# Expert rows in blocks of 128 and 64 instead of blocks of 128, and even halves, in a mixture-of-experts layer on one core

## The edit

Each half has 16 tiles. An expert's rows are cut into blocks of 64; pairs of them form blocks of 128 as long as the half's 96 places for such blocks last, and the rest go to 128 blocks of 64. Both kinds are handled in groups of 512 rows: 24 groups of four 128-row blocks and 16 groups of eight 64-row blocks per half, alternating, 80 groups in all. In a group of 64-row blocks every 128 turned rows meet two experts' weights, one for each 64 rows: 48 gate and up matmuls with 64 columns instead of 24 with 128, and 16 down matmuls instead of 8, where the second expert's is made first for all 128 rows and the first's then overwrites the upper 64. The fetch of such a group is eight transfers of 64 rows instead of four of 128. The table, the places and the keys that recover the weights get more steps for the two kinds; the number of row buffers goes from 25 to 23. The diff, cut to its core:

```diff
-HALF = (14, 18)
+HALF = (16, 16)
-TILES = tuple(-(-(8 * n + E - 1) // GT) * GT for n in HALF)
-NGG = sum(TILES) // GT
-NROW = 25
+SUB = P // 2
+NPAIRED = (16 * HT - E) // 2
+NSINGLE = -(-(16 * HT + E - 1 - 2 * NPAIRED) // (2 * GT)) * 2 * GT
+NGA, NGB = NPAIRED // GT, NSINGLE // (2 * GT)
+NG = NGA + NGB
+NGG = NHALF * NG
+ORDER = sorted([(0, n) for n in range(NGA)] + [(1, n) for n in range(NGB)], key=lambda kn: (kn[1] + 0.5) / (NGA, NGB)[kn[0]])
+NROW = 23
...
         def group_at(g):
-            return int(g >= NG), (g - NG if g >= NG else g) * GT
+            kind, n = ORDER[g % NG]
+            return g // NG, kind, NPAIRED * kind + GT * (1 + kind) * n, GT * (1 + kind)
+        def fetched(g):
+            return 16 * sum(group_at(i)[3] for i in range(g % 4, g + 1, 4))
...
             def fetch(g):
                 v = rows(g)
+                h, kind, a, n = group_at(g)
                 for q in range(GT):
                     if g >= 2 and q % 2 == 0:
                         sp.wait_ge(R_["tp"], NT + 2 * (g - 2) + q // 2 + 1)
-                    sp.dma_start(RAW[g % 2][:, q, :], xs[group_at(g)[0]][bass.ds(v[q], P), :]).then_inc(d_xr[g % 4], 16)
+                    if kind == 0:
+                        sp.dma_start(RAW[g % 2][:, q, :], xs[h][bass.ds(v[q], P), :]).then_inc(d_xr[g % 4], 16)
+                    else:
+                        for s in range(2):
+                            sp.dma_start(RAW[g % 2][s * SUB:(s + 1) * SUB, q, :], xs[h][bass.ds(v[2 * q + s], SUB), :]).then_inc(d_xr[g % 4], 16)
...
-                if g == NG + 4:
-                    sp.wait_ge(M["key8"], NT // 2)
+                if g == NG + 6:
...
             def own_places(h):
-                own = P1[:, FROM[h]:FROM[h + 1], :]
-                dve.scalar_tensor_tensor(own, OFF[:, h:h + 1, :].to_broadcast([P, HALF[h], E]), float(P), own, ALU.mult, ALU.add).then_inc(M["ix"], 1)
+                for n in range(2):
+                    own, k = P1[:, FROM[h] + 8 * n:FROM[h] + 8 * n + 8, :], 8 * h + 4 * n
...
+                    dve.scalar_tensor_tensor(own, OFF[:, h:h + 1, :].to_broadcast([P, 8, E]), float(P), own, ALU.mult, ALU.add).then_inc(M["ix"], 1)
...
+                    dve.scalar_tensor_tensor(LATER, TEND[:, h:h + 1, :].to_broadcast([P, 8, E]), float(P), own, ALU.mult, ALU.is_lt).then_inc(M["ix"], 1)
...
+                    dve.tensor_tensor(LATER, LATER, DELTA[:, h:h + 1, :].to_broadcast([P, 8, E]), ALU.mult).then_inc(M["ix"], 1)
...
+                    dve.scalar_tensor_tensor(own, LATER, float(P), own, ALU.mult, ALU.add).then_inc(M["ix"], 1)
...
             def gate_up(g, q, v):
-                wx = RW[:, bass.ds(v[q], 1), :].rearrange("p a w -> p (a w)")
-                split(gub[j][:, q * P:(q + 1) * P], lambda a, w, k: wx[:, w * SW + k * P:w * SW + (k + 1) * P],
-                      lambda a, w, k: XTP[j][:, q, a * KT + k, :]).then_inc(M["gu"], 1)
+                parts = len(v) // GT
+                for s in range(parts):
+                    part = slice(s * P // parts, (s + 1) * P // parts)
+                    wx = RW[:, bass.ds(v[parts * q + s], 1), :].rearrange("p a w -> p (a w)")
+                    mm = split(gub[j][:, q * P + part.start:q * P + part.stop], lambda a, w, k: wx[:, w * SW + k * P:w * SW + (k + 1) * P],
+                               lambda a, w, k: XTP[j][:, q, a * KT + k, part])
+                mm.then_inc(M["gu"], 1)
...
             def down(g, v):
-                    wx = RW[:, bass.ds(v[q], 1), KT * P:SW].rearrange("p a w -> p (a w)")
-                    o = yb[j][q // 2][:, q % 2, :]
-                    pe.matmul(o, IH[j][:, q, :], wx, start=True, stop=False)
-                    mm = pe.matmul(o, IL[j][:, q, :], wx, start=False, stop=True)
+                    parts = len(v) // GT
+                    wx = [RW[:, bass.ds(v[parts * q + s], 1), KT * P:SW].rearrange("p a w -> p (a w)") for s in range(parts)]
+                    for s in reversed(range(parts)):
+                        part = slice(0, (s + 1) * P // parts)
+                        o = yb[j][q // 2][part, q % 2, :]
+                        pe.matmul(o, IH[j][:, q, part], wx[s], start=True, stop=False)
+                        mm = pe.matmul(o, IL[j][:, q, part], wx[s], start=False, stop=True)
                 mm.then_inc(M["dn"], 1)
```

More of the change, by code:

```diff
@@ L115, in route_table @@
     put("ident", np.eye(P))
-    put("eid", np.broadcast_to(np.arange(E)[None, :] + 0.25, (P, E)))
+    put("eid", np.broadcast_to((np.arange(E)[None, :] + 0.25) / E, (P, E)))
     put("base", np.broadcast_to(np.arange(E)[None, :] * (RS // P) + 1, (P, E)))
@@ L126, in tile_columns @@
     at, out = 0, {}
-    for name, width in (("tix", TMAX), ("t128", TMAX), ("thr", HX), ("ebase", 1)):
+    for name, width in (("tix", TMAX), ("t128", TMAX), ("thr", 2 * HT), ("ebase", 1)):
         out[name] = (at, at + width)
@@ L139, in put @@
         t[:, a:z] = block
-    put("tix", np.arange(TMAX)[None, :])
-    put("t128", np.arange(TMAX)[None, :] * P + P)
-    put("thr", np.arange(HX)[None, :] * P)
+    paired, single = np.arange(NPAIRED), np.arange(NSINGLE)
+    put("tix", np.concatenate([paired, single])[None, :])
+    put("t128", np.concatenate([paired * P + P, single * SUB + P])[None, :])
+    put("thr", np.arange(2 * HT)[None, :] * SUB)
     put("ebase", np.minimum(np.arange(P), E - 1)[:, None] * RS + P)
@@ L287, in flamingo_block @@
     spare = arena[:, last_at - XW // 2:last_at].bitcast(F16)
-    ROW = [kept16[:, XW * n:XW * (n + 1)] for n in range(7)] + [carve([XW], F16) for _ in range(NROW - 18)]
-    ROW += [kept16[:, XW * n:XW * (n + 1)] for n in range(7, 15)] + [spare]
-    ROW += [arena[:, last_at - XW // 2 - NHALF * E - XW // 2 * n:last_at - XW // 2 - NHALF * E - XW // 2 * (n - 1)].bitcast(F16) for n in (2, 1)]
+    ROW = [kept16[:, XW * n:XW * (n + 1)] for n in range(9)] + [carve([XW], F16) for _ in range(NROW - 16)]
+    ROW += [kept16[:, XW * n:XW * (n + 1)] for n in range(9, 15)] + [spare]
     at_row = kept.bitcast(I32)[:, 15 * XW // 2:15 * XW // 2 + NT * 8].rearrange("p (t k) -> p t k", k=8)
@@ L298, in flamingo_block @@
     WU = KDS[:, :, :].rearrange("p a b -> p (a b)").rearrange("p (t e) -> p t e", e=E)
-    off_at = last_at - XW // 2 - NHALF * E
-    OFF = arena[:, off_at:off_at + NHALF * E].rearrange("p (h e) -> p h e", h=NHALF)
+    off_at = last_at - XW // 2 - 3 * NHALF * E
+    OFF, TEND, DELTA = (arena[:, off_at + n * NHALF * E:off_at + (n + 1) * NHALF * E].rearrange("p (h e) -> p h e", h=NHALF) for n in range(3))
     MK, SUM = ([carve([E], F16) for _ in range(2)] for _ in range(2))
@@ L308, in flamingo_block @@
     shared = carve([H])
-    cnt, ntw, endc, offc = (carve([NHALF]) for _ in range(4))
-    GTC, ntf, ntf128, padf, AT = carve([NHALF, HX]), carve([NHALF], F16), carve([NHALF], F16), carve([NHALF], F16), carve([NHALF, TMAX], F16)
+    cnt, ntw, npr, endc, offc, take, rest, gend, gstart = (carve([NHALF]) for _ in range(9))
+    GTC, AT = carve([NHALF, 2 * HT]), carve([NHALF, TMAX], F16)
+    nprf, takef, takef128, restf, restf64, half_rest, padf, padb = (carve([NHALF], F16) for _ in range(8))
     AB, OH = carve([NHALF, TMAX], F16), carve([NHALF, TMAX], F16)
@@ L331, in flamingo_block @@
     bias_part, one16 = EB[0:1].rearrange("p a e -> p (a e)").bitcast(BF16), FS[:, 14:15].bitcast(BF16)[:, 0:1]
-    assert used[0] <= off_at - XW, used[0]
+    assert used[0] <= off_at, used[0]
     xs = [nc.dram_tensor(f"xs{h}", (XROWS, XW), F16, kind="Internal").ap() for h in range(NHALF)]
-    ys = [nc.dram_tensor(f"ys{h}", (TILES[h] * P, H), F32, kind="Internal").ap() for h in range(NHALF)]
+    ys = [nc.dram_tensor(f"ys{h}", (NG * GT * P, H), F32, kind="Internal").ap() for h in range(NHALF)]
     used[0] = 0
@@ L482, in flamingo_block @@
         FILLS = 16 * NHALF * (NPAIR - 1)
-        IX_DONE = NHALF + NT + 1
+        IX_OWN = 8 * NHALF
+        IX_DONE = IX_OWN + NT + 1
         ADDS = 8
@@ L582, in rows @@
             def rows(g):
[L583 to L584 removed]
+                h, kind, a, n = group_at(g)
+                _, v = nc.values_load_multi_w_load_instructions(TAB[0:1, h, 1, a:a + n], engines=[sp.engine], min_val=0, max_val=XROWS - P,
                                                                 skip_runtime_bounds_check_because="the table's rows all lie inside")
@@ L1307, in _ @@
             dve.wait_ge(R_["table"], NHALF)
+            dve.tensor_reduce(npr[0:E], GTC[0:E].rearrange("p h (n two) -> p h n two", two=2)[:, :, :, 1], AX.X, ALU.add).then_inc(R_["table"], 1)
             dve.tensor_reduce(ntw[0:E], GTC[0:E], AX.X, ALU.add).then_inc(R_["table"], 1)
             dve.wait_ge(R_["table"], NHALF + 1)
-            dve.tensor_copy(ntf[0:E], ntw[0:E]).then_inc(R_["table"], 1)
-            dve.tensor_scalar(ntf128[0:E], ntw[0:E], float(P), None, ALU.mult).then_inc(R_["table"], 1)
@@ L1312, in _ @@
-            dve.scalar_tensor_tensor(padf[0:E], ntw[0:E], float(P), cnt[0:E], ALU.mult, ALU.subtract).then_inc(R_["table"], 1)
```

(95 more changed lines are left out.)

64 lines of the change are left out of this document (34 added, 30 removed).

## The program it belongs to

```python
logits = x @ gate_w.T                                  # x: 4096 x 256
topv, topi = jax.lax.top_k(logits, 8)
rw = softmax(topv)
W = zeros((N, 64)).at[arange(N)[:, None], topi].set(rw)
gu = einsum('nh,eih->nei', x, gu_w)                    # 128 = gate and up, 64 each
inter = silu(gu[..., :64]) * gu[..., 64:]
out = einsum('nei,ehi->nh', inter * W[:, :, None], dp_w)
out = out + sigmoid(x @ sh_gate1_w.T) * shared_expert(x)
```

## Baseline

| what | value |
|---|---|
| median of 3 runs | 1602.88 us (1598.15 to 1604.52) |
| the profiled execution, and its span | 1597.88 us, 1596.1 us |
| TensorE busy (matmuls; weight loads) | 945.0 us, 59%; 663.5 us, 42% |
| VectorE busy | 1054.3 us, 66% |
| ScalarE busy | 699.4 us, 44% |
| GpSimd busy | 706.1 us, 44% |
| granted TensorE clock, mean (1 is full speed) | 0.778 |
| DMA moved | 221.50 MB, 139 GB/s on the mean |

### Its profile

How to read it: one execution, slowest core, us unless ns; L and a number is a source line. 1 busy time by engine, 2 the same in 40 slices (tenths; PEclk the granted TensorE clock), 3 DMA queues, 4 the chain that set the end, 5 groups by cost and what they waited for, 6 DMA issues and landing times. The chain is left out here.

```text
span 1596.1 us, 31315 instructions
## 1 busy us (share of the span) xinstructions
PE 945.0 (59%) x9394; PEld 663.5 (42%) x9394; DVE 1054.3 (66%) x2645; ACT 699.4 (44%) x1370; POOL 706.1 (44%) x800
## 2 busy tenths in 40 slices
PE   5799742101111216888846666776577677767676
PEld 3455421101111116777735555655355445532233
DVE  6799874302232326999926766667578776859898
ACT  5699742101111205666624443445344444551764
POOL 4467655775666570000151333341578676327000
PEclk9899955555555558999969778789678888989977
DMA  5977612222222236888856767676822232100011
GB/s 165 250 227 225 193 66 73 92 105 71 89 86 86 79 115 197 269 259 260 256 161 217 227 208 217 196 226 194 195 82 78 80 88 78 35 1 0 14 40 53
DMA packets 198114, 221.50 MB, mean 139 GB/s; under 512 B 44957, under 2 KB 176862, under 8 KB 197726
## 3 DMA queue, kind: packets, MB, share of 16 engines
q1 hardware_dynamic: 173406, 152.72, 31.6%
q0 software_dynamic: 24576, 67.14, 13.5%
HBM read 114.66 MB, written 105.12 MB: 138 GB/s over the span
## 5 line engine op out<-in xcount | busy, mean ns | idle before, releaser
L1745 PE MATMUL bank<-arena,region 128*128 128x128 f16 x2496 | 245.7, 238 | 45.9 <-issue 33.5
L767 POOL DMA_INDIRECT xs<-V x176 | 170.5, 969 | 92.6 <-issue 47.0
L1745 PEld LDWEIGHTS bank<-arena,region 128*128 (+1 forms) x2496 | 184.2, 107 | 63.8 <-issue 56.5
L1819 PE MATMUL bank<-arena 128*128 128x128 f16 x1536 | 165.3, 232 | 59.8 <-DMA arena<-xs 40.6
L1745 PE MATMUL bank<-arena 128*128 128x65 f16 x192 | 16.4, 243 | 244.6 <-ACT arena L881 155.4
L1076 DVE TENSOR_REDUCE arena<-bank 128x8 f32<-128x512 f32 x192 | 123.6, 683 | 43.5 <-remote 26.0
L1471 DVE COPY arena<-bank 128x1024 f16<-128x1024 f16 x96 | 65.4, 681 | 127.3 <-remote 92.1
L929 ACT COPY arena<-bank 128x1024 f16<-128x1024 f16 x96 | 96.7, 1007 | 107.6 <-PE bank L1819 56.0
L1819 PEld LDWEIGHTS bank<-arena 128*128 128x128 f16 x1536 | 111.8, 105 | 68.8 <-DMA arena<-xs 44.7
L814 ACT ACTIVATE arena<-bank 128x512 f32<-128x512 f32 x192 | 108.1, 604 | 59.9 <-PE bank L1629 41.2
L744 POOL DMA_INDIRECT arena<-ys,idx x88 | 88.0, 1000 | 100.1 <-DVE x L1453 71.8
(11 more groups left out here) (232 smaller groups left out, 2505.6 us busy)
## 6 DMA issues: line engine op xcount, KB each, us to landing
arena<-xs SPq DMA_DIRECT2D x384, 128.0 KB
ys<-arena SPq DMA_DIRECT2D x96, 512.0 KB
xs<-idx SPq DMA_DIRECT2D x52, 256.0 KB, 3.1
arena<-in_wpairs SPq DMA_DIRECT2D x32, 256.0 KB, 2.9
arena<-in_wpairs SPq DMA_DIRECT2D x64, 128.0 KB, 3.2
out<-arena SPq DMA_DIRECT2D x16, 256.0 KB, 2.2
xs<-idx SPq DMA_DIRECT2D x8, 384.0 KB, 3.5
xs<-V POOLq DMA_INDIRECT x176
```

The source lines that it names most:

```text
L767: pool.indirect_dma_start(xs[half_of(t)], bass.IndirectOffsetOnAxis(ap=at_row[:, t, n % 8:n % 8 + 1], axis=0), ROW[t % NROW], None).then_i ...
L1745: mm = pe.matmul(o, lhs(a, w, k), rhs(a, w, k), start=(n == 0), stop=(n == 3 * KT - 1))
L1819: mm = pe.transpose(tpm[q // 2][:, q % 2, m, :], RAW[g % 2][:, q, m * P:(m + 1) * P], rcv("ident"))
```

## A guess before measuring

VectorE was taken to bound the first stage before and TensorE after, with no engine above 66% in the second. The terms +35 - 45 + 6 - 15 = -19 us gave 1583 us, range 1548 to 1620.

## On the chip

The kernel now needs 1.2% more time.

The changed kernel takes 1625.88 us (median of 9 runs, 1613.74 to 1629.62) against 1603.81 us of the kernel before (10 runs, 1598.15 to 1619.07): ratio 1.012, 95% interval 1.0086 to 1.0155. It is about 20 us slower; 1583 us had been forecast. The profiled execution took 1625.92 us, its span is 1624.1 us.

A forecast was written before the change was run, and what follows sets the result against it.

The forecast's parts named there:

- The first stage 30 us longer, for TensorE, and 5 for the longer places: First half's groups ahead of the gathers: 24 x 4.1 + 16 x 7 = 210 us, 30 more, plus some 5.
- The second stage 45 us shorter, from 52 groups at 6.2 us and 40 at about 7: Groups interleaved with the first half's gathers and additions: 40 at about 7 us, 280 us instead of about 325.
- The table 6 us later, for its longer chain: Ahead of the first fetch: more VectorE steps of about half a microsecond each in the table's chain add 6 us.
- 15 us off behind the groups, 20 at the most: Second attention: 16 of 144 gathers go, at most 16 x 1.3 us = 20 us off; 15 taken.
- The strongest way to the other side: Second stage at 8 us a group, 320 us, attention gives nothing: about 1630 us; chance of slower by over 0.5%: 0.20.

## Review

### Why the prediction was wrong

The forecast was 1583 us, faster by about 20; the kernel became 1.2% slower (ratio 1.012, interval 1.0086 to 1.0155).

**The main cause.** The 80 groups of the changed kernel take no less time than the 96 before, because a group of 64-row blocks costs more than the groups saved. With the first half's gathers left out, which disturb the second stage, the two stages of groups took 423.5 us in the changed kernel and 400.5 us in the one before. The rise in a group's mean, in the first stage from 4.03 to 5.24 us, has two causes of about equal height, and either is enough to hold it. TensorE: two experts for 128 rows mean 12 weight loads, 0.90 us in the median, where six took 0.38, and 16 down matmuls in 2.65 us instead of eight in 0.8, with 0.2 us idle at every change between weights of 128 and 64 columns. SyncE: a 64-row transfer took 0.468 us to issue and a 128-row one 0.332 to 0.350, so a group of eight held the queue for 7.3 us and one of four for 3.1 to 4.3. With the second expert's matmuls left out the groups still took 5.08 us and the kernel 1610.0 us, ratio 1.0005 to the kernel before; with four transfers of 128 rows instead of eight they took 4.98 us, ratio 1.0012; with both changes together 4.26 us, and the ratio fell to 0.9731. So either alone gave back about 1.1% and both together 3.9%: with groups as cheap as before, the change would have paid.

The Trainium skill, "DMA: Bandwidth & Descriptors", section "Rules for kernel authors", says that two transfers to disjoint partition halves are not worth it, since they run one after the other on the same DMA engines, and that one over 128 partitions is to be used. The advice fits here, for a cost that the section does not name: two issues of 0.468 us stand where one of 0.332 stood; whether the halves also move one after the other no run here shows. The Trainium skill, "TensorE: Matmul & The Clock Gate", section "LDWEIGHTS (loading the stationary operand)", says that a load's time goes with the columns of the weight and not with its contraction rows. For gate and up the trace agrees: the weight has 128 columns in both kernels, and a load took 98 ns on the mean in both, so half the rows to each expert left twice the loads at no less time for each. For the down part it does not: a load of 64 columns took 0.11 us beside 0.10 for one of 128.

**The later start.** That the kernel became slower, and not merely no faster, seems to come for the most part from ahead of the groups. With even halves alone and blocks of 128 the kernel took as long as the kernel before (ratio 0.9997). Against that trace (1606.1 us) the changed kernel's is 18.0 us longer: the first results 16.0 us later, the first stage 15.5 longer, the second 7.8 shorter, and what follows 5.7 shorter. These are single executions, and the first results came at 625 to 642 us in the five kernels with blocks of 64. What makes them late was not found (more in the item on the table, below).

**Step by step.**

- *The first stage 30 us longer, for TensorE, and 5 for the longer places:* it was 31.1 us longer. The size was right, the mechanism half. A 64-row group was put at 6.1 us of TensorE, near 7 with the register loads and transfers. The trace gives TensorE alone about 7.0, an estimate from four turnings of 0.25, four times 12 loads at the mean of 0.83, and 2.65 for the down part. The register loads and transfers are not an addition to that but a second limit of the same height.
- *The second stage 45 us shorter, from 52 groups at 6.2 us and 40 at about 7: this is the step that failed.* It took 338.1 us instead of 331.0, 52 us more than the change forecast. Two things were wrong in it. The 6.2 us were read where gathers interleave with the groups, and the whole of them was scaled with the number of groups. And the 64-row groups, dearer in the first stage, were charged nothing here but their additions. With the gathers left out the second stage took 227.3 us in the kernel before and 217.1 in the changed one: 4.37 and 5.43 us a group. So 12 fewer groups saved not 74 us (12 x 6.2) but 52 (12 x 4.37), and 40 groups dearer by 1.06 took 42 of these back: 10.2 us were left. The gathers took the other 103.7 us in the kernel before (112 gathers) and 121.0 in the changed one (128), 0.93 and 0.95 us each, so 16 more of them cost 17.3, and the stage grew by 7.1.
- This split is not a law. By it the second stage of the even halves would take 331 us (48 x 4.37 + 128 x 0.95), and it took 345.9; with both costs of the 64-row groups taken away it would take about 292 (40 x 4.26 + 128 x 0.95), and it took 315.7. So cheaper groups gain less beside the gathers than the split says, and why stays open.
- *The table 6 us later, for its longer chain:* the table was ready at 593.8 us instead of 577.9, and the first group's results came 16.2 us later. But the chain itself took 12.5 us (581.28 to 593.76) against 11.0 (566.95 to 577.93). The other 14.3 us were there before it began: the last tile was ranked that much later. Even halves alone had 10.3 of these, but a chain of 6.6 us, and their first results came at 615.4 us, as before. So against the kernel before the longer chain is not what made the start late; whether the 23 row buffers instead of 25 or something else did stays open.
- *15 us off behind the groups, 20 at the most:* it was 26.4 us, with 16 gathers fewer there; the even halves alone took 21 off, so the bound was too low. They gave nothing to the whole, since the first stage grew by 16 us and the second by 15.
- *The strongest way to the other side, 1630 us with a second stage of 320 us set by TensorE and the transfers' issue, and nothing gained behind the groups:* the time came close, in part by luck. Gathers and dearer groups together made the second stage longer still, 338.1 us, and what followed the groups did get shorter.

### What to carry to other kernels

Padding that is cut away by smaller blocks is worth what the limiting engine does less, not the share of rows: here 16 of 96 groups went, and VectorE, which had set the pace, was eased, while TensorE and the queue that issues the fetches each took over at 5 us a group. Price a smaller block on every engine that pays by the piece (weight loads, transfer issues), and in every stage; where two come out alike expect that mending one shows almost nothing. A time per group that was read beside other work has to be split into what goes with the groups and what goes with that work before it is scaled.

### What the runs showed of the hardware

- A 64-row transfer (64 rows of 1 KB) took 0.468 us of SyncE's queue at the least, a 128-row one 0.332.
- While GpSimd issued its gathers, TensorE's stream crawled: in the burst from 1007.5 to 1017.4 us its matmuls ran on until about 1010.7 us, then came one to three at a time every 0.7 to 1.4 us until 1019.0, and the profile shows no wait that would account for it. What holds them was not found.
- The granted TensorE clock followed: it was 1.00, the full level, from 1007 to 1012 us, and 0.50, the lower one, from 1018 to 1023, right behind the crawl. From 900 to 980 us it was 0.82 on the mean in the changed kernel and 0.99 in the same kernel without the gathers:

```profile
900.00:980.00 80.00, 54.90 (x619) 39.84 (x618) 46.43 (x96) 26.81 (x39) 29.43 (x30) 0.82 0.62 186
```

```profile
900.00:980.00 80.00, 71.82 (x922) 53.99 (x921) 70.58 (x137) 41.29 (x61) 0.00 (x0) 0.99 0.65 198
```
